# FFN product kept in PSUM, low parts on one engine, units of the FFN in a new order

## The chip, the cores and the metric

One core of one Trainium2 chip runs the whole kernel. The metric is the time of one execution on the device in microseconds, lower is better. The engines are TensorE (PE, matmuls; PEld its weight loads), VectorE (DVE), ScalarE (ACT), GpSimd (POOL) and SyncE (SP, which issues the DMAs).

## The reference

One layer of cross attention and a mixture-of-experts FFN, over x of 4 x 256 x 128 and a context of 4 x 512 x 128, 16 heads of 8.

```python
x = x + _L0_xattn_ref(ctx, ctx, _layernorm(x), mask, W_out, b_out)
x = x + _L0_ffn_ref(_layernorm(x), gate_w, gate_bias, w1, w2, w3, sw1, sw2, sw3)
# in _L0_ffn_ref:
scores = softmax(xt @ gate_w.T)
_, indices = top_k(scores + gate_bias, 2)         # 8 experts, the two best
combine = one-hot of indices, weighted by their scores
y = sum over e of _mlp(xt, w1[e], w2[e], w3[e]) * combine[:, e:e+1]
z = _mlp(xt, sw1, sw2, sw3)                       # the shared expert
# _mlp(x, w1, w2, w3) = (silu(x @ w1.T) * (x @ w3.T)) @ w2.T, 256 inner channels
```

## The kernel before, in words

Attention runs over 16 steps (4 blocks of 256 tokens, 4 groups of heads) of four tiles each; it ends at about 149 us, and the FFN of the first three blocks' tokens is prepared while it runs. The FFN computes all nine experts for all 1024 tokens, in 18 units: one expert (0 is the shared one, 1 to 8 are routed) and one half of 512 tokens. `UNITS` lists them; unit v uses buffer v % 2 of everything that is double. Every fp32 product is done as three matmuls on a high part (rounded to fp32r) and a low part (what the rounding left): `three`, line 1101 to 1106.

A unit runs through five engines' steps:
- PE `h1(v)`: 6 matmuls into PSUM banks 0 and 1; waits for silu(v-1), which empties these banks.
- PE `h3(v)`: 6 matmuls into banks 2, 3 or 4, 5.
- ACT `silu(v)` (L475) from PSUM into the SBUF buffer `sil[v % 2]`.
- POOL `scale(v)` (L704), routed units alone: `sil` times the router's weight of each token, in place. The weights come by DMA (`load_cb`) from a DRAM copy, `comb`, that `store_comb(half)` writes once the router has run for that half.
- DVE `gate_unit(v)` (L904): the product of `sil` and h3 into an SBUF buffer `gat[v % 2]`.
- ACT `gate_high(v)` (L482): the high part of the product, into `g_p[v % 2][0]` (named g_p for even units, k_st for odd ones).
- DVE `gate_low(v)` (L909): the low part; that of unit 0 is on POOL (L710).
- PE `down(v)`: 6 matmuls that add the unit's output into banks 6 or 7 (y), two units later (LAG).

The last two units (CUT and LAST) do the DVE and ACT steps in two halves (L942, L946, L508, L514). Experts 0 to 4 have their weights split beforehand. Those of 5 to 8 are split inside the loop, where `split_behind(v)` says: `w_high` on ACT (L430) and `w_low` on POOL (L642), into the slots of experts 1 to 4 once these are done.

Each engine runs its instructions in the written order; semaphores join them (`sil_ok`, `scaled_ok`, `gat_ok`, `gh_ok`, `gl_ok` count the steps above, `y_ok` the down products). At the FFN's beginning the last block still has to pass the output projection (wout), the second layer norm (POOL: vareps L530, rstd L532; DVE: xhat L748), its transposition (xT), the copies xn2 and its high part on ACT (L420, L422) and low part on DVE (L921, `xl_ok`), the router (`route_scores`, `route_exp`, `route_weights` L825 to L840) and `cwT`, the transposed weights, which ACT copies (L411) for `store_comb(1)`. Units of the second half need `xl_ok`, and their scaling the stored weights. The order of this work is written out by hand on each engine. Within the loop ACT issues silu(v), then gate_high(v-1), then w_high.

## Time and profile before

| | before |
|---|---|
| times of three runs, us | 242.84, 245.4, 246.0 (median 245.4) |
| the profiled execution | 245.6 us, of which the span of instructions 243.8 us |
| TensorE busy | 215.5 us (88%), mean granted clock 0.972 |
| VectorE, ScalarE, GpSimd busy | 173.3 us (71%), 145.1 us (59%), 138.4 us (57%) |
| DMA | 15.72 MB, 64 GB/s over the span |

The span reaches from the first to the last instruction. The timeline merges equal instructions that follow each other (x6: six of them); a bracket gives the idle time before and what ended it. The granted clock is given as a share of 2.4 GHz.

### The profile page before, as it was taken

The numbers are of one execution on the slowest core, as the hardware profiler recorded it, in microseconds if no ns is written. First come the engines' busy times: TensorE is split into PE (matmuls) and PEld (weight loads), VectorE is DVE, ScalarE is ACT, GpSimd is POOL, SyncE is SP. The second block draws the span as 40 slices with busy tenths as digits, with TensorE's granted clock in tenths as the row PEclk, the third lists the DMA queues.
The fourth block names the chain that finished last, engine by engine and source line by source line (L and its number), as shares of the span: only waits on it lengthen the run. The fifth ranks groups of instructions, "written<-read, shape, count | busy, mean of one in ns | idle before, by whom it ended". The sixth has DMA issues, their size and how long they took to land.

```text
span 243.8 us, 4702 instructions
## 1 busy us (share of the span) xinstructions
PE 215.5 (88%) x1734; PEld 135.7 (56%) x1734; DVE 173.3 (71%) x413; ACT 145.1 (59%) x179; POOL 138.4 (57%) x209
## 2 busy tenths in 40 slices
PE   0496999999999999999999998679499999999993
PEld 0252554555455545555554545558368888778771
DVE  5789876888668786787679711659954676877784
ACT  4562667777577766776757867365133646646541
POOL 6874884866827686507214720842606679788520
PEclk9996899999999999999999999979979999999999
DMA  6348910460002710000200004200006241511002
GB/s 179 106 82 193 344 54 3 86 131 0 5 3 65 147 49 3 0 3 3 67 0 3 0 14 141 87 3 0 0 6 206 72 140 26 165 61 43 3 0 86
DMA packets 12231, 15.72 MB, mean 64 GB/s; under 512 B 1264, under 2 KB 7472, under 8 KB 12208
## 3 DMA queue, kind: packets, MB, share of 16 engines
q1 hardware_dynamic: 11680, 15.15, 22.4%
q8 instruction: 14, 0.23, 0.4%
q10 hardware_dynamic: 528, 0.26, 0.4%
q14 instruction: 9, 0.07, 0.1%
HBM read 12.49 MB, written 0.56 MB: 54 GB/s over the span
## 4 chain that ended last, share of the span: by engine, by line
PE 58%; DVE 22%; issue 8%; ACT 8%; DMA 2%; POOL 1%; DVEq 0%; POOLq 0%
PE ps L1105 14%; PE ps L1090 12%; PE ps L1077 12%; PE ps L1035 8%; DVE junk L772 8%; PE ps L1068 4%; DVE prob L904 4%; DVE k_st L909 2%; PE ps L990 2%; PE ps L982 2%; DMA vN<-in_ctx 2%; PE ps L1099 1%; ACT k_st L482 1%; ACT g_p L482 1%; ACT prob L457 1%
## 5 line engine op out<-in xcount | busy, mean ns | idle before, releaser
L772 DVE CUSTOM_DVE_ANT_0 junk<-ps,mask_b 128x512 bf16<-128x512 f32 x128 | 82.2, 686 | 20.8 <-PE ps L1035 17.6
L457 ACT ACTIVATE prob<-ps 128x1024 f32<-128x1024 f32 x64 | 65.4, 1025 | 37.4 <-PE ps L1077 37.4
L704 POOL TENSOR_TENSOR prob<-prob 128x1024 f32<-128x1024 f32 x16 | 38.8, 2425 | 37.4 <-ACT prob L475 27.7
L1035 PE MATMUL ps<-k_st,q_st 51*128 51x512 bf16 x128 | 42.3, 406 | 5.3 <-DVE rmax L772 1.2
L1068 PE MATMUL ps<-q_st,k_st 51*128 51x256 bf16 x256 | 41.0, 279 | 0.0
L1077 PE MATMUL ps<-identb,mask_b 128*128 128x256 bf16 x256 | 39.9, 280 | 0.0
L1090 PE MATMUL ps<-prob,v_st 128*32 128x256 f32 x512 | 34.1, 385 | 0.7 <-DVE o_nat L785 0.7
L1105 PE MATMUL ps<-xn_p,w_p 128*128 128x512 f32 x120 | 32.1, 414 | 0.3 <-ACT cwT L411 0.3
L1077 PEld LDWEIGHTS ps<-identb,mask_b 128*128 128x128 bf16 x256 | 20.1, 99 | 15.9 <-issue 14.2
L475 ACT ACTIVATE prob<-ps 128x1024 f32<-128x1024 f32 x17 | 17.5, 1028 | 15.8 <-PE ps L1105 15.8
L1105 PEld LDWEIGHTS ps<-xn_p,w_p 128*128 128x128 f32 x120 | 22.9, 196 | 6.5 <-ACT cwT L411 1.0
L611 POOL CAST q_wide<-rmax 128x8 bf16<-128x8 f32 x16 | 4.7, 293 | 37.4 <-DVE rmax L772 37.4
L1035 PEld LDWEIGHTS ps<-k_st,q_st 51*128 51x128 bf16 x128 | 11.6, 95 | 24.6 <-issue 13.0
L1105 PE MATMUL ps<-xn_p,k_st 128*128 128x512 f32 x96 | 23.9, 397 | 0.0
L909 DVE TENSOR_TENSOR k_st<-prob,k_st 128x1024 fp32r<-128x1024 f32 x8 | 17.2, 2155 | 8.0 <-ACT k_st L482 8.0
L904 DVE TENSOR_TENSOR prob<-prob,ps 128x1024 f32<-128x1024 f32 x16 | 19.3, 1209 | 2.6 <-POOL prob L704 2.6
L1090 PEld LDWEIGHTS ps<-prob,v_st 128*32 128x32 f32 x512 | 13.7, 109 | 12.6 <-issue 5.6
L1105 PEld LDWEIGHTS ps<-xn_p,k_st 128*128 128x128 f32 x96 | 17.9, 188 | 4.2
L482 ACT CAST k_st<-prob 128x1024 fp32r<-128x1024 f32 x8 | 8.4, 1047 | 12.7 <-DVE prob L904 12.7
L909 DVE TENSOR_TENSOR g_p<-prob,g_p 128x1024 fp32r<-128x1024 f32 x7 | 9.4, 1347 | 8.2 <-ACT g_p L482 8.2
L1068 PEld LDWEIGHTS ps<-q_st,k_st 51*128 51x128 bf16 x256 | 13.4, 95 | 2.0 <-issue 1.4
L482 ACT CAST g_p<-prob 128x1024 fp32r<-128x1024 f32 x8 | 8.4, 1046 | 8.5 <-DVE prob L904 8.5
(122 smaller groups left out, 315.3 us busy)
## 6 DMA issues: line engine op xcount, KB each, us to landing
prob<-comb_dram SPq DMA_DIRECT2D x16, 256.0 KB, 3.2
w_raw<-in_ffn SPq DMA_DIRECT2D x9, 384.0 KB, 4.6
k_st<-k_part SPq DMA_DIRECT2D x36, 64.0 KB
mask_i<-in_mask SPq DMA_DIRECT2D x4, 512.0 KB, 4.9
vN<-in_ctx SPq DMA_DIRECT2D x1, 768.0 KB, 8.0
kT<-in_ctxT SPq DMA_DIRECT2D x1, 512.0 KB, 8.8
xs<-in_x SPq DMA_DIRECT2D x1, 384.0 KB, 6.0
vN<-in_ctx ACTq DMA_DIRECT2D x1, 256.0 KB, 3.7
```

Of the source, the lines that this page charges most:

```text
L457: nc.scalar.activation(prob[n % 2][:, u].rearrange("p j q -> p (j q)"), ps[:, bank:bank + 2, :].rearrange("p a q -> p (a q)"), ACT.Exp, sc ...
L475: nc.scalar.activation(sil[v % 2], ps[:, H1(v):H1(v) + MT, :].rearrange("p m t -> p (m t)"), ACT.Silu).then_inc(sil_ok, 1)
L482: nc.scalar.copy(g_p[v % 2][0].rearrange("p m t -> p (m t)"), gat[v % 2]).then_inc(gh_ok, 1)
L704: G.tensor_tensor(s, s, cb[k % 3].unsqueeze(1).broadcast_to([P, MT, HALF]), ALU.mult).then_inc(scaled_ok, 1)
L772: V.tensor_tensor_reduce(out=junk[:, c, :], in0=ps[:, max_bank(n, w, c), :], in1=mask_b[:, QT * b + t, :], scale=1.0, scalar=LOWEST, op0=A ...
L904: V.tensor_tensor(gat[v % 2], sil[v % 2], ps[:, bank:bank + MT, :].rearrange("p m t -> p (m t)"), ALU.mult).then_inc(gat_ok, 1)
L909: V.tensor_tensor(g_p[v % 2][1].rearrange("p m t -> p (m t)"), gat[v % 2], g_p[v % 2][0].bitcast(F32).rearrange("p m t -> p (m t)"), ALU.s ...
L1035: T.matmul(ps[:, max_bank(n, w, c), :], rows(q_st, b, c)[:, 2 * g + i, P * t:P * (t + 1)], rows(k_st, b, c)[:, 2 * g + i, :], start=True, ...
L1068: T.matmul(ps[:, 2 * (u % 2) + c, SQ * i:SQ * (i + 1)], rows(k_st, b, c)[:, 2 * g + i, P * u:P * (u + 1)], rows(q_st, b, c)[:, 2 * g + i, ...
L1077: ins = T.matmul(out[:, :, P * t:P * (t + 1)], mask_b[:, QT * b + t, P * u:P * (u + 1)], identb[:], start=False, stop=(t == QT - 1), skip_ ...
L1090: ins = T.matmul(ps[32 * j:32 * j + 32, PVB, 0:SQ], v_st[:, n % GROUPS, u, j, :], prob[n % 2][:, u, j, :], start=(u == 0), stop=(u == KT - 1),
L1105: ins = T.matmul(ps[:, bank, :], lhs[a], rhs[b], start=start and k == 0, stop=stop and k == 2, skip_group_check=True)
```

## The change

The product no longer has a buffer in SBUF. `gate_unit` writes it over h3 in PSUM (`product(v)`); the high part is copied from there, and the low part reads it there. So `h3(v)` waits for the low part of unit v-2 (`gl_ok`) and not for its product (`gat_ok`). All low parts are on VectorE. The shared expert's second half moves from the last place to unit 5, so the last unit is (8, 1), a routed one, whose scaling VectorE does in halves (semaphore `last_scaled`). The weights of experts 5 to 8 are split behind units 8, 10, 12, 14 instead of 7, 9, 11, 13. The beginning is written in another order on every engine, and in the loop ScalarE issues silu(v), then gate_high(v).

```diff
--- before.py
+++ after.py
@@ -65,8 +65,8 @@
 
 
 W_SLOTS = 5
-UNITS = ([(e, 0) for e in range(W_SLOTS)] + [(e, 1) for e in range(1, W_SLOTS)]
-         + [(e, h) for e in range(W_SLOTS, E + 1) for h in range(NHALF)] + [(0, 1)])
+UNITS = ([(e, 0) for e in range(W_SLOTS)] + [(e, 1) for e in range(W_SLOTS)]
+         + [(e, h) for e in range(W_SLOTS, E + 1) for h in range(NHALF)])
 LAST = len(UNITS) - 1
 CUT = LAST - 1
 LAG = 2
@@ -81,10 +81,13 @@
     return sum(e > 0 for e, _ in UNITS[:v])
 
 
+PAIRED = 2 * W_SLOTS - 2
+
+
 def split_behind(v):
 
-    e = W_SLOTS + (v - W_SLOTS - LAG) // 2
-    return e if v >= W_SLOTS + LAG and (v - W_SLOTS - LAG) % 2 == 0 and e <= E else None
+    e = W_SLOTS + (v - PAIRED) // 2
+    return e if v >= PAIRED and (v - PAIRED) % 2 == 0 and e <= E else None
 
 
 def gated(v, m=MT - 1):
@@ -181,7 +184,6 @@
             return prob[0][:, i].rearrange("p j q -> p (j q)")
 
         sil = [reuse(0), reuse(1)]
-        gat = [reuse(2), reuse(3)]
         k_wide = prob[1][:].rearrange("p k j q -> p (k j q)").bitcast(BF16)[:, 0:KT * HEADS * RG].rearrange(
             "p (k h w) -> p k h w", k=KT, h=HEADS)
         cb = [prob[1][:, i, 0:HALF // SQ].rearrange("p j q -> p (j q)") for i in range(3)]
@@ -237,12 +239,19 @@
         w_in = sems("w_in")
         wh_ok, wl_ok = sem("wh_ok"), sem("wl_ok")
         h1_ok, h3_ok, sil_ok, scaled_ok = sem("h1_ok"), sem("h3_ok"), sem("sil_ok"), sem("scaled_ok")
-        gat_ok, gh_ok, gl0_ok, gl_ok, y_ok, ot_ok, out_done = (
-            sem("gat_ok"), sem("gh_ok"), sem("gl0_ok"), sem("gl_ok"), sem("y_ok"), sem("ot_ok"), sem("out_done"))
+        gat_ok, gh_ok, gl_ok, y_ok, ot_ok, out_done = (
+            sem("gat_ok"), sem("gh_ok"), sem("gl_ok"), sem("y_ok"), sem("ot_ok"), sem("out_done"))
+
+        last_scaled = sem("last_scaled")
 
         def low_ready(v, m=MT - 1):
 
-            return (gl_ok, gated(v, m) - 1) if v else (gl0_ok, 1)
+            return gl_ok, gated(v, m)
+
+
+        def product(v):
+
+            return ps[:, H3[v % 2]:H3[v % 2] + MT, :].rearrange("p m t -> p (m t)")
 
 
 
@@ -349,7 +358,7 @@
             for v in range(1, W_SLOTS):
                 load_cb(v)
             store_comb(1)
-            for v in range(W_SLOTS, LAST):
+            for v in range(W_SLOTS + 1, LAST + 1):
                 load_cb(v)
                 if split_behind(v) and split_behind(v) < E:
                     load_w(split_behind(v) + 1)
@@ -479,33 +488,37 @@
                 act.wait_ge(gat_ok, v + 1)
                 if v >= 2:
                     act.wait_ge(y_ok, v - 1)
-                nc.scalar.copy(g_p[v % 2][0].rearrange("p m t -> p (m t)"), gat[v % 2]).then_inc(gh_ok, 1)
+                nc.scalar.copy(g_p[v % 2][0].rearrange("p m t -> p (m t)"), product(v)).then_inc(gh_ok, 1)
 
             pv_copy(STEPS - 1)
             silu(0)
             oT_copy(B - 1)
             silu(1)
             gate_high(0)
+            x_copy(B - 1)
+            silu(2)
             gate_high(1)
-            silu(2)
-            x_copy(B - 1)
             route_exp(1)
+            gate_high(2)
             silu(3)
-            gate_high(2)
+            gate_high(3)
             silu(4)
-            gate_high(3)
+            gate_high(4)
             cwT_copy(1)
-            for v in range(5, LAST):
+            silu(5)
+            gate_high(5)
+            for v in range(6, CUT):
                 silu(v)
-                gate_high(v - 1)
+                gate_high(v)
                 if split_behind(v):
                     w_high(split_behind(v))
+            silu(CUT)
 
             def gate_high_tile(v, m):
                 act.wait_ge(gat_ok, gated(v, m))
                 if m == 0:
                     act.wait_ge(y_ok, v - 1)
-                nc.scalar.copy(g_p[v % 2][0][:, m, :], gat[v % 2][:, HALF * m:HALF * (m + 1)]).then_inc(gh_ok, 1)
+                nc.scalar.copy(g_p[v % 2][0][:, m, :], ps[:, H3[v % 2] + m, :]).then_inc(gh_ok, 1)
 
             for m in range(MT):
                 gate_high_tile(CUT, m)
@@ -704,16 +717,10 @@
                 G.tensor_tensor(s, s, cb[k % 3].unsqueeze(1).broadcast_to([P, MT, HALF]), ALU.mult
                                 ).then_inc(scaled_ok, 1)
 
-            scale(1)
             deviation(1, B - 1)
-            pool.wait_ge(gh_ok, 1)
-            G.tensor_tensor(g_p[0][1].rearrange("p m t -> p (m t)"), gat[0],
-                            g_p[0][0].bitcast(F32).rearrange("p m t -> p (m t)"), ALU.subtract).then_inc(gl0_ok, 1)
-            scale(2)
-            scale(3)
-            scale(4)
-            for v in range(5, LAST):
-                scale(v)
+            for v in range(1, LAST):
+                if UNITS[v][0]:
+                    scale(v)
                 if split_behind(v):
                     w_low(split_behind(v))
 
@@ -898,15 +905,11 @@
                     dve.wait_ge(scaled_ok, routed(v + 1))
                 else:
                     dve.wait_ge(sil_ok, v + 1)
-                if v >= 2:
-                    dve.wait_ge(*low_ready(v - 2))
-                bank = H3[v % 2]
-                V.tensor_tensor(gat[v % 2], sil[v % 2], ps[:, bank:bank + MT, :].rearrange("p m t -> p (m t)"),
-                                ALU.mult).then_inc(gat_ok, 1)
+                V.tensor_tensor(product(v), sil[v % 2], product(v), ALU.mult).then_inc(gat_ok, 1)
 
             def gate_low(v):
                 dve.wait_ge(gh_ok, v + 1)
-                V.tensor_tensor(g_p[v % 2][1].rearrange("p m t -> p (m t)"), gat[v % 2],
+                V.tensor_tensor(g_p[v % 2][1].rearrange("p m t -> p (m t)"), product(v),
                                 g_p[v % 2][0].bitcast(F32).rearrange("p m t -> p (m t)"),
                                 ALU.subtract).then_inc(gl_ok, 1)
 
@@ -914,36 +917,39 @@
             stats(1, B - 1)
             gate_unit(0)
             center(1, B - 1)
-            gate_unit(1)
+            gate_low(0)
             c = slice(SQ * (B - 1), SQ * B)
             dve.wait_ge(xn2_ok, B)
             dve.wait_ge(xh_ok, B)
             V.tensor_tensor(xn2_p[1][:, c], xn2[:, c], xn2_p[0][:, c].bitcast(F32), ALU.subtract).then_inc(xl_ok, 1)
-            gate_low(1)
+            gate_unit(1)
             gate_copy(B - 1)
             route_scores(1)
+            gate_low(1)
             gate_unit(2)
+            gate_low(2)
             route_weights(1)
-            gate_low(2)
-            gate_unit(3)
-            gate_low(3)
-            for v in range(4, CUT):
+            for v in range(3, CUT):
                 gate_unit(v)
                 gate_low(v)
             for v in range(CUT, LAST + 1):
                 tiles = [slice(HALF * m, HALF * (m + 1)) for m in range(MT)]
-                dve.wait_ge(h3_ok, v + 1)
-                dve.wait_ge(*low_ready(v - 2))
                 for m in range(MT):
+                    own = sil[v % 2][:, tiles[m]]
+                    bank = ps[:, H3[v % 2] + m, :]
                     if v == LAST:
+                        k = routed(v)
+                        dve.wait_ge(cb_in[k % 3], 16 * (k // 3 + 1))
                         dve.wait_ge(sil_ok, LAST + m + 1)
+                        V.tensor_tensor(own, own, cb[k % 3], ALU.mult).then_inc(last_scaled, 1)
+                        dve.wait_ge(last_scaled, m + 1)
                     else:
                         dve.wait_ge(scaled_ok, routed(v + 1))
-                    V.tensor_tensor(gat[v % 2][:, tiles[m]], sil[v % 2][:, tiles[m]], ps[:, H3[v % 2] + m, :],
-                                    ALU.mult).then_inc(gat_ok, 1)
+                    dve.wait_ge(h3_ok, v + 1)
+                    V.tensor_tensor(bank, own, bank, ALU.mult).then_inc(gat_ok, 1)
                 for m in range(MT):
                     dve.wait_ge(gh_ok, gated(v, m))
-                    V.tensor_tensor(g_p[v % 2][1][:, m, :], gat[v % 2][:, tiles[m]],
+                    V.tensor_tensor(g_p[v % 2][1][:, m, :], ps[:, H3[v % 2] + m, :],
                                     g_p[v % 2][0][:, m, :].bitcast(F32), ALU.subtract).then_inc(gl_ok, 1)
             for c, y_there in OUTPUTS:
                 dve.wait_ge(y_ok, y_there)
@@ -1163,7 +1169,7 @@
             def h3(v, tiles=range(MT)):
                 h = UNITS[v][1]
                 if v >= 2:
-                    pe.wait_ge(gat_ok, v - 1)
+                    pe.wait_ge(*low_ready(v - 2))
                 elif v == 1:
                     pe.wait_ge(sil_ok, 1)
                 else:
@@ -1201,28 +1207,17 @@
             h3(1)
             h1(2)
             misc_op("xT", last)
+            misc_op("gate", last)
             h3(2)
-            misc_op("gate", last)
             pe.wait_ge(on_ok, STEPS)
             down(0)
-            h1(3)
-            down(1)
-            h3(3)
-            h1(4)
-            h3(4)
-            down(2)
-            misc_op("cwT", 1)
-            misc_free(len(misc_all))
-            h1(5)
-            down(3)
-            h3(5)
-            for v in range(6, len(UNITS) + LAG):
-                if v < LAST:
+            for v in range(3, len(UNITS) + LAG):
+                if v <= LAST:
                     h1(v)
                     h3(v)
-                if v == LAST:
-                    h3(v)
-                    h1(v)
+                if v == W_SLOTS:
+                    misc_op("cwT", 1)
+                    misc_free(len(misc_all))
                 down(v - LAG)
```

ScalarE's order where the loop of units begins, before. L411 is `cwT_copy(1)`, each L475 a silu (the first one that of unit 5), each L482 a high part; g_p0_0 is the buffer of even units, k_st3 that of odd ones.

```order
L411 COPY cwT<-ps 32x128 [waits comb_out,misc_written]
L475 ACTIVATE prob0<-ps 128x1024 [waits gat_ok,h1_ok]
L482 CAST g_p0_0<-prob0 128x1024 [waits y_ok,gat_ok]
L475 ACTIVATE prob0<-ps 128x1024 [waits gat_ok,h1_ok]
L482 CAST k_st3<-prob0 128x1024 [waits y_ok,gat_ok]
L475 ACTIVATE prob0<-ps 128x1024 [waits gat_ok,h1_ok]
```

The same place after the change (L420 is `cwT_copy(1)`, L484 silu, L491 the high part).

```order
L420 COPY cwT<-ps 32x128 [waits comb_out,misc_written]
L484 ACTIVATE prob0<-ps 128x1024 [waits gat_ok,h1_ok]
L491 CAST k_st3<-ps 128x1024 [waits y_ok,gat_ok]
L484 ACTIVATE prob0<-ps 128x1024 [waits gat_ok,h1_ok]
L491 CAST g_p0_0<-ps 128x1024 [waits y_ok,gat_ok]
L484 ACTIVATE prob0<-ps 128x1024 [waits gat_ok,h1_ok]
```

Behind silu of unit 5 there stood the high part of unit 4 (g_p0_0); now it is that of unit 5 (k_st3), read from ps.

VectorE where the FFN begins, before, from the product of unit 0 to that of unit 2: L904 are products, L748 xhat of the last block, L921 the low part of xn2, L909 a low part, L796 to L818 the router's start.

```order
L904 TENSOR_TENSOR prob0<-prob0,ps 128x1024 [waits sil_ok,h3_ok]
L748 TENSOR_SCALAR xhat1<-x1,mv1,rstd1 128x128 [waits rstd_ok1]
L748 TENSOR_SCALAR xhat1<-x1,mv1,rstd1 128x128
L904 TENSOR_TENSOR prob0<-prob0,ps 128x1024 [waits scaled_ok,h3_ok]
L921 TENSOR_TENSOR xn2_p1<-xn2,xn2_p0 128x256 [waits xh_ok,xn2_ok]
L909 TENSOR_TENSOR k_st3<-prob0,k_st3 128x1024 [waits gh_ok]
L796 COPY lg<-ps 128x16 [waits misc_written]
L817 TENSOR_REDUCE r1<-lg 128x4 [waits lg_ok]
L818 TENSOR_TENSOR ex<-lg,r1 128x32 [waits r_chain]
L904 TENSOR_TENSOR prob0<-prob0,ps 128x1024 [waits gl0_ok,scaled_ok,h3_ok]
```

The same after (L908 products, L755 xhat, L912 low parts, L924 xn2's low part, L803 to L825 the router).

```order
L908 TENSOR_TENSOR ps<-prob0,ps 128x1024 [waits sil_ok,h3_ok]
L755 TENSOR_SCALAR xhat1<-x1,mv1,rstd1 128x128 [waits rstd_ok1]
L755 TENSOR_SCALAR xhat1<-x1,mv1,rstd1 128x128
L912 TENSOR_TENSOR g_p0_1<-ps,g_p0_0 128x1024 [waits gh_ok]
L924 TENSOR_TENSOR xn2_p1<-xn2,xn2_p0 128x256 [waits xh_ok,xn2_ok]
L908 TENSOR_TENSOR ps<-prob0,ps 128x1024 [waits scaled_ok,h3_ok]
L803 COPY lg<-ps 128x16 [waits misc_written]
L824 TENSOR_REDUCE r1<-lg 128x4 [waits lg_ok]
L825 TENSOR_TENSOR ex<-lg,r1 128x32 [waits r_chain]
L912 TENSOR_TENSOR k_st3<-ps,k_st3 128x1024 [waits gh_ok]
L908 TENSOR_TENSOR ps<-prob0,ps 128x1024 [waits scaled_ok,h3_ok]
L912 TENSOR_TENSOR g_p0_1<-ps,g_p0_0 128x1024 [waits gh_ok]
```

The low parts of units 0 and 2 have come in ahead of xn2's low part and of the router's weights (L832 on, which stand next); the product of unit 1 stands behind xn2's low part.

GpSimd at the same place, before (L704 scaling, L530 and L532 the last block's rstd, L710 the low part of unit 0).

```order
L704 TENSOR_TENSOR prob0<-prob0,prob1 128x1024 [waits sil_ok,cb_in0]
L530 TENSOR_SCALAR vareps1<-mv1 128x2 [waits stat_ok1]
L532 TENSOR_TENSOR rstd1<-vareps1,mhalf 128x2 [waits eps_ok1]
L710 TENSOR_TENSOR g_p0_1<-prob0,g_p0_0 128x1024 [waits gh_ok]
L704 TENSOR_TENSOR prob0<-prob0,prob1 128x1024 [waits sil_ok,cb_in1]
```

GpSimd after (L717 scaling, L543 and L545 rstd).

```order
L543 TENSOR_SCALAR vareps1<-mv1 128x2 [waits stat_ok1]
L545 TENSOR_TENSOR rstd1<-vareps1,mhalf 128x2 [waits eps_ok1]
L717 TENSOR_TENSOR prob0<-prob0,prob1 128x1024 [waits sil_ok,cb_in0]
L717 TENSOR_TENSOR prob0<-prob0,prob1 128x1024 [waits sil_ok,cb_in1]
```

The last block's rstd now stands ahead of the first scaling, and the low part of unit 0 is gone.

## Rows read from the trace of the kernel before

**Rows 1.** The page: the span, and busy tenths of PE in 40 equal slices.

```profile
span 243.8 us, 4702 instructions
PE   0496999999999999999999998679499999999993
```

**Rows 2.** Timeline of PE: start us, us, engine, line, operation, tiles, count [idle before].

```profile
159.65 0.64 PE L1004 MATMUL ps<-cs,xhat 128*128 128x128 f32 x2 [2.95 <-DVE xhat L748]
...
176.60 2.82 PE L1105 MATMUL ps<-g_p,w_p 128*128 128x512 f32 x6 [3.38 <-DVE g_p L909]
...
179.98 1.75 PE L1105 MATMUL ps<-xn_p,w_p 128*128 128x512 f32 x6 [0.34 <-ACT cwT L411]
...
188.53 2.96 PE L1105 MATMUL ps<-xn_p,k_st 128*128 128x512 f32 x12
191.33 1.55 PE L1105 MATMUL ps<-k_st,w_p 128*128 128x512 f32 x6
...
222.22 1.54 PE L1105 MATMUL ps<-g_p,w_p 128*128 128x512 f32 x6
...
226.57 1.64 PE L1105 MATMUL ps<-k_st 128*128 128x512 f32 x6
```

**Rows 3.** Groups of 180 to 240 us: count, busy us, mean ns, idle before.

```profile
L704 POOL TENSOR_TENSOR prob<-prob 128x1024 f32<-128x1024 f32 x12 | 29.0, 2418 | 17.6 <-DMA prob<-comb_dram 9.7 <-ACT prob L475 7.9
...
L904 DVE TENSOR_TENSOR prob<-prob,ps 128x1024 f32<-128x1024 f32 x12 | 14.5, 1210 | 2.6 <-POOL prob L704 2.6
```

**Rows 4.** Timeline of ACT: cwT copy, high parts, silu, w_high.

```profile
179.67 0.25 ACT L411 COPY cwT<-ps 32x128 f32<-32x128 f32 x1 [0.91 <-PE ps L1014]
...
188.79 1.05 ACT L482 CAST k_st<-prob 128x1024 fp32r<-128x1024 f32 x1 [1.83 <-DVE prob L904]
190.13 1.03 ACT L475 ACTIVATE prob<-ps 128x1024 f32<-128x1024 f32 x1 [0.28 <-PE ps L1105]
192.27 1.05 ACT L482 CAST g_p<-prob 128x1024 fp32r<-128x1024 f32 x1 [1.11 <-DVE prob L904]
193.22 0.83 ACT L430 CAST w_p<-w_raw 128x768 fp32r<-128x768 f32 x1
...
229.65 1.03 ACT L475 ACTIVATE prob<-ps 128x1024 f32<-128x1024 f32 x1 [0.92 <-PE ps L1105]
```

**Rows 5.** Timeline of DVE: xhat, a product, low parts, the last halves.

```profile
156.90 2.61 DVE L748 TENSOR_SCALAR xhat<-x,mv,rstd 128x128 f32<-128x128 f32 x2 [1.33 <-POOL rstd L532]
...
187.54 1.22 DVE L904 TENSOR_TENSOR prob<-prob,ps 128x1024 f32<-128x1024 f32 x1 [2.56 <-POOL prob L704]
189.88 1.23 DVE L909 TENSOR_TENSOR k_st<-prob,k_st 128x1024 fp32r<-128x1024 f32 x1 [1.12 <-ACT k_st L482]
...
223.59 2.92 DVE L909 TENSOR_TENSOR k_st<-prob,k_st 128x1024 fp32r<-128x1024 f32 x1 [1.12 <-ACT k_st L482]
...
238.17 1.29 DVE L946 TENSOR_TENSOR k_st<-prob,k_st 128x512 fp32r<-128x512 f32 x2
```

**Rows 6.** Timeline of POOL: low part of unit 0, scalings, w_low.

```profile
156.83 2.34 POOL L710 TENSOR_TENSOR g_p<-prob,g_p 128x1024 fp32r<-128x1024 f32 x1
...
185.06 4.77 POOL L704 TENSOR_TENSOR prob<-prob 128x1024 f32<-128x1024 f32 x2 [9.69 <-DMA prob<-comb_dram]
191.30 2.40 POOL L704 TENSOR_TENSOR prob<-prob 128x1024 f32<-128x1024 f32 x1 [1.47 <-ACT prob L475]
194.13 2.37 POOL L642 TENSOR_TENSOR w_p<-w_raw,w_p 128x768 fp32r<-128x768 f32 x1 [0.43 <-ACT w_p L430]
...
212.27 2.17 POOL L642 TENSOR_TENSOR k_st<-w_raw,k_st 128x768 fp32r<-128x768 f32 x1 [0.76 <-ACT k_st L430]
214.39 2.40 POOL L704 TENSOR_TENSOR prob<-prob 128x1024 f32<-128x1024 f32 x1
```

**Rows 7.** Windows: span, busy us of PE, PEld, DVE, ACT, POOL, then PEclk, DMA.

```profile
160.00:162.00 2.00, 2.00 (x7) 1.61 (x6) 0.63 (x1) 1.33 (x2) 0.00 (x0) 0.50 0.00 0
...
178.00:180.00 2.00, 1.66 (x6) 0.78 (x4) 1.21 (x2) 1.01 (x2) 0.00 (x0) 0.50 0.00 0
180.00:182.00 2.00, 2.00 (x8) 1.67 (x9) 1.15 (x2) 0.24 (x1) 0.00 (x0) 0.96 0.03 8
```

## The prediction, made before the result was known

> **What bounds the kernel now.** I began with the page's span and its 40 slices [rows 1]: TensorE (PE) has a busy digit of 9 nearly everywhere, with two dips (6, 7 in the slices from 152 to 165 us and 4 in that from 171 to 177 us), both where the FFN begins. Its timeline [rows 2] shows why: 2.95 us waiting for the normalised last block (xhat), 3.38 us waiting for a low part. After 179.98 us it runs without a real pause: `h1` and `h3` of one unit (x12) and the down product of the unit two back (x6) repeat, 222.22, 226.57. A group of six matmuls takes 1.40 us (188.53 to 191.33 for twelve is 2.80), so a unit needs 4.2 us of PE at full clock, and the silu rows of units 7 and 16 (190.13 and 229.65 us [rows 4]) stand 39.5 us apart for nine units: 4.39 each. So PE sets the pace of the FFN; the other three engines have slack. Of the whole program only the first 30 us of the FFN and the last 10 offer anything to gain. The groups of instructions [rows 3] and ScalarE's timeline [rows 4] give the durations: scaling on POOL 2.42 us, the product 1.21, silu 1.03, the cast to the high part 1.05.
>
> **The ring that the change closes.** For each routed unit the order of dependence is silu (ScalarE, ACT), scaling by the router's weight (POOL), product (VectorE, DVE), high part (ACT), low part (DVE). Before, ACT issues `silu(v)` and then `gate_high(v-1)`: it looks at the result of unit v only after silu(v+1), so two units are in flight. The changed program issues `silu(v)`, then `gate_high(v)`: the order excerpt behind cwT shows the cast into k_st3 (odd units) where the cast into g_p0 (even) was. ACT executes in order, so silu(v+1) stands behind gate_high(v), which waits for product(v), which waits for scale(v), which waits for silu(v). That is a ring, whose period no idle engine can shorten. Start to start, from unhindered handoffs:
> silu to scale 1.17 us (190.13 to 191.30 [rows 4, 6]); scale to product 2.48 (185.06 to 187.54 [rows 5, 6]); product to high part 1.25 (187.54 to 188.79 [rows 4, 5]); high part to ACT's next instruction 0.95 (192.27 to 193.22 [rows 4]). Sum 5.85 us against PE's 4.2. From here PE waits 1.65 us in each unit and the ring is the bound.
>
> **Weight splits enter the ring.** Experts 5 to 8 have their weights split in the loop, now behind units 8, 10, 12 and 14, between gate_high(v) and silu(v+1). w_high delays ACT; then POOL starts w_low 0.91 us after w_high's start (193.22 to 194.13) and holds it 2.12 us (212.27 to 214.39 [rows 4, 6]), with scale(v+1) queued behind. From the high part: 0.95 + 0.91 + 2.12 = 3.98 us to the next scale instead of 0.95 + 1.17 = 2.12. Extra 1.86 us, four times: 7.4. Before, both lay in slack. Behind scale(v+1) queue product(v+1), gate_high(v+1) and silu(v+2), and then h1(v+3) on PE.
> Silu(7) to silu(16): 9 x 5.85 + 7.4 = 60.1 us, against 39.5 before: **+20.6**.
>
> **The beginning, worked through to silu(7).** POOL now does vareps and rstd ahead of scale(1): rstd is ready at about 155.5 instead of 156.86. VectorE's xhat then collides with scale(1) as it did with the low part at 156.83 [rows 5, 6] (xhat took 2.61 us, of which only 0.34 lay behind the end of the POOL instruction at 159.17), so xhat ends at about 155.5 + 2.41 + 0.33 = 158.3, not 159.5. x_copy no longer stands behind gate_high(1) and silu(2): xn2 is there at 159.1, its low part (xl_ok) at 160.0. Product(1) ends at 161.2, high(1) 162.3, low(1) 163.5, product(2) 164.7, high(2) 165.8, low(2) 167.0, now ahead of route_weights, so the 3.38 us wait before down(2) goes. What is late next: silu(3) stands behind high(2) and its table load of 1.28 us, and ends at 168.1. Scale(3) on POOL (to 170.6) blocks the two-input steps of route_weights, which ends at 172.4 and has product(3) behind it: 173.6. High(3) 174.7, silu(4) 175.8, scale(4) 178.2, product(4) 179.4, high(4) 180.5. Only then can ACT do cwT_copy(1), for which PE waits in front of down(3): before it ran at 179.67, now at 180.5. Silu(5) 181.8, product(5) 183.1, high(5) 184.2, silu(6) 185.2. The router weights landed 5.39 us behind the copy (179.67 to 185.06), so at 185.9: scale(6) to 188.3, product(6), high(6), and silu(7) starts at **190.6**, against 190.13. The whole gain at the start is given back by then: **+0.5**. If PE stands still about 3 us again near 156 to 160 and 173 to 176, its clock drops to 1.2 GHz for some 3.4 us each time as in [rows 7]; the first lies before a wait for silu(3), the second may add 0.5.
>
> **The end.** From silu(16) to the end of the span it takes 243.8 - 229.65 = 14.15 us now. After the change: silu(16) at 250.7, scale(16) to 254.3, two half products to 255.6, high parts to 256.3, silu(17) in halves to 257.3. The last unit is routed, so VectorE scales each half itself: two more instructions of 0.69 us (taken from the half-size L946 row, 1.29 for two that overlap a little [rows 5]) ahead of the products; last product 259.65, last high part 260.3, last low part 261.0. From the end of the last low part (239.46) to the span's end was 4.35 us: 265.3. So 14.6 us, **+0.5**.
>
> **Edits at nothing.** POOL loses low(0) (2.34 us), which DVE takes at 158.3 us, where it would wait. The product in PSUM: no row has VectorE writing there. L904 reads one operand from PSUM and takes 1.21 us, L909 unhindered with all in SBUF 1.23 (189.88 [rows 5]); I take 1.21. Bounds: 1.03, the shortest pass over 1024 elements in these rows (the silu), and 2.42 if reading and writing PSUM alternate. ACT reads PSUM in silu in 1.03 and SBUF in the cast in 1.05 [rows 4]: no difference. Low parts that read PSUM should no longer lose to POOL (L909 took 2.92 us at 223.59 [rows 5]), which frees DVE time that the ring does not need, since the low part is outside it. h3(v) now waits for low(v-2), not product(v-2): low(v-2) ends 7.1 us behind silu(v-2), h3(v) is issued no earlier than 5.85 + 1.03 + 1.4 = 8.3 behind it. Covered by 1.2 us; uncovered, PE would lose the difference but has 1.65 to spare.
> The Trainium skill ("Perfetto Trace Analysis", Optimizing Scalar/DVE Operations) gives VectorE about 60 ns of access overhead on SBUF and 125 on PSUM, and ScalarE 93 and 51. As an estimate from that page the period would be about 0.02 us longer and the sum 0.2 us more; the rows of this trace show no such difference, and the sum goes by them.
>
> **Sum.** Profiled span 243.8 + 0.5 + 20.6 + 0.5 = 265.4. The profiled execution was 245.6 us long with a span of 243.8, so 1.8 us lie outside: 267.2. Its time is within 0.2 of the shown median of 245.4. I predict 267 us.
>
> **Rivals.**
> *Not slower: PE stays the bound.* The start's relief and unblocked low parts then count, some 2 us: 243. This needs the ring to be under 4.2 us, that is a POOL scaling under 0.75 us instead of 2.40; all twelve behind 180 us average 2.42 (L704 [rows 3]), and the one at 191.30 took 2.40 [rows 6]. Chance 3%.
> *A shorter ring,* if PSUM operands shorten product and cast or handoffs overlap, 0.6 to 1.3 us per unit: 255 to 261. Nothing in the rows speaks for it. 4%.
> *VectorE pays twice in PSUM.* 1.21 us more on each of about 12 products in the ring: +14.5, 281. 6%.
> *PE's clock.* Waits of 1.65 us, and about 3.5 at a split, come in every unit, and the two waits of 2.95 and 3.38 us were followed by 1.2 GHz [rows 7]. At that level a unit costs 8.4 us, more than the ring. If it held all through, silu(7) to silu(16) would be 75.6 us: 283. Against it: in both cases the clock came back while PE worked on; a drop inside one burst lengthens 4.2 us by 1.7 to 5.9, and h1(v+1) is due only 4.8 us behind silu(v), with 2.8 needed. So isolated drops are hidden. 5%.
> *Forecast,* ring as computed: 262 to 273, 82%.
>
> **How the numbers follow.** The range 261 to 277 holds the forecast and part of either dear rival (a product of up to 2.0 us). A change under 2% (4.9 us) could hardly be told from none. Slower by over 2%: all but the first rival, 96%; within 2%: 3%; faster: 1%.
>
> **What would show it.** In the profile after: PE idle before h1 with ScalarE's silu as the releaser, about 1.7 us in each unit, more behind splits; silu starts 5.85 us apart, 7.7 across a split; the chain of waits made of silu, POOL scaling, product, cast; low parts at 1.2 us without the 2.9 ones; the head level with before at silu(7). Wrong if PE runs through from 180 us, if the product in PSUM exceeds 1.3 us, or if the clock row shows long stretches below 1.

## The result, and the profile after

The changed kernel takes 266.72 us (median of 4 runs, 266.22 to 267.57), the kernel before 244.41 us (4 runs, 242.84 to 246.0): a ratio of 1.0912, 95% interval 1.0847 to 1.0977. It is slower by 9%; 267 us was forecast. The profiled execution has a span of 264.6 us (265.4 forecast). In all rounds the times of the kernel before fall into two groups, near 243.3 and 245.7 us, so a difference of under 1% against it is uncertain, and the ratios leave out one run of 334.08 us of e5_early_cwT and one of 669.25 us of e6_psum_in_before.

The page after, as in [rows 1]. PE's busy digits, 9 in nearly every slice of the FFN before, are now 6 or 7 in most.

```profile
span 264.6 us, 4706 instructions
PE   0588999999999999999999968969976666688682
```

Groups of instructions with the columns of [rows 3], here of the whole span: DVE's product now waits for the scaling 32.6 us in all (2.6 before), ACT's high parts for the product 30.4 and 28.1 us (12.7 and 8.5 before).

```profile
L717 POOL TENSOR_TENSOR prob<-prob 128x1024 f32<-128x1024 f32 x15 | 36.1, 2405 | 42.0 <-ACT prob L484 34.2
L908 DVE TENSOR_TENSOR ps<-prob,ps 128x1024 f32<-128x1024 f32 x16 | 19.6, 1226 | 32.6 <-POOL prob L717 32.6
...
L491 ACT CAST k_st<-ps 128x1024 fp32r<-128x1024 f32 x8 | 8.1, 1013 | 30.4 <-DVE ps L908 30.4
...
L491 ACT CAST g_p<-ps 128x1024 fp32r<-128x1024 f32 x8 | 8.1, 1014 | 28.1 <-DVE ps L908 28.1
```

ScalarE's timeline after, units 7 to 9 and unit 16, as in [rows 4].

```profile
191.07 1.03 ACT L484 ACTIVATE prob<-ps 128x1024 f32<-128x1024 f32 x1
196.01 1.01 ACT L491 CAST k_st<-ps 128x1024 fp32r<-128x1024 f32 x1 [3.91 <-DVE ps L908]
196.92 1.03 ACT L484 ACTIVATE prob<-ps 128x1024 f32<-128x1024 f32 x1
201.86 1.01 ACT L491 CAST g_p<-ps 128x1024 fp32r<-128x1024 f32 x1 [3.91 <-DVE ps L908]
202.77 0.83 ACT L439 CAST w_p<-w_raw 128x768 fp32r<-128x768 f32 x1
203.50 1.03 ACT L484 ACTIVATE prob<-ps 128x1024 f32<-128x1024 f32 x1
...
250.02 1.03 ACT L484 ACTIVATE prob<-ps 128x1024 f32<-128x1024 f32 x1
```

From silu(7) to silu(8) it is 5.85 us: between them ScalarE does one high part of 1.01 us, for which it waited 3.91 us. The partners in the ring, GpSimd and VectorE, in the same stretch ([rows 5, 6] before):

```profile
192.24 2.40 POOL L717 TENSOR_TENSOR prob<-prob 128x1024 f32<-128x1024 f32 x1 [3.45 <-ACT prob L484]
...
203.68 1.80 POOL L655 TENSOR_TENSOR w_p<-w_raw,w_p 128x768 fp32r<-128x768 f32 x1 [3.19 <-ACT w_p L439]
205.44 2.40 POOL L717 TENSOR_TENSOR prob<-prob 128x1024 f32<-128x1024 f32 x1
```

```profile
194.75 1.23 DVE L908 TENSOR_TENSOR ps<-prob,ps 128x1024 f32<-128x1024 f32 x1 [2.31 <-POOL prob L717]
197.05 1.23 DVE L912 TENSOR_TENSOR k_st<-ps,k_st 128x1024 fp32r<-128x1024 f32 x1 [1.08 <-ACT k_st L491]
```

Silu 191.07, scaling 192.24, product 194.75, high part 196.01, silu 196.92: 1.17, 2.51, 1.26, 0.91 us. TensorE's timeline shows who waits, as in [rows 2]:

```profile
198.09 3.03 PE L1111 MATMUL ps<-xn_p,k_st 128*128 128x512 f32 x12 [1.43 <-ACT prob L484]
200.96 1.57 PE L1111 MATMUL ps<-k_st,w_p 128*128 128x512 f32 x6
205.54 3.06 PE L1111 MATMUL ps<-xn_p,w_p 128*128 128x512 f32 x12 [3.01 <-POOL w_p L655]
...
211.66 3.05 PE L1111 MATMUL ps<-xn_p,w_p 128*128 128x512 f32 x12 [1.65 <-ACT prob L484]
```

The 20.8 us between the two spans (264.6 and 243.8): the FFN up to silu(7) takes 0.9 us more (191.07 against 190.13), silu(7) to silu(16) 58.95 against 39.52, +19.4; from silu(16) to the end 14.58 against 14.15, +0.4.

### The profile page after: what moved, and what is told of

It reads as the page before. It is cut to its first block, busy times and chain, and to the rows that moved or that the text cites. A ratio compares the mean times of both kernels' runs of the same rounds, so it can differ in the third digit from the quotient of the medians.

```text
span 264.6 us, 4706 instructions
## 1 busy us (share of the span) xinstructions
PE 220.6 (83%) x1734; PEld 138.1 (52%) x1734; DVE 166.6 (63%) x416; ACT 143.7 (54%) x179; POOL 131.1 (50%) x207
## 4 chain that ended last, share of the span: by engine, by line
PE 60%; DVE 18%; ACT 8%; issue 6%; POOL 5%; DMA 1%; POOLq 1%; DVEq 0%; ACTq 0%
PE ps L1111 19%; PE ps L1096 11%; PE ps L1083 11%; PE ps L1041 8%; DVE junk L779 7%; PE ps L1074 4%; ACT prob L484 3%; DVE ps L908 2%; PE ps L996 2%; POOL prob L717 2%; PE ps L988 2%; DMA vN<-in_ctx 1%; POOL w_p L655 1%; PE ps L1105 1%; DVE xhat L755 1%
## 5 line engine op out<-in xcount | busy, mean ns | idle before, releaser
L779 DVE CUSTOM_DVE_ANT_0 junk<-ps,mask_b 128x512 bf16<-128x512 f32 x128 | 82.3, 687 | 20.8 <-PE ps L1041 17.5
L717 POOL TENSOR_TENSOR prob<-prob 128x1024 f32<-128x1024 f32 x15 | 36.1, 2405 | 42.0 <-ACT prob L484 34.2
L1111 PE MATMUL ps<-xn_p,w_p 128*128 128x512 f32 x120 | 33.8, 431 | 11.2 <-POOL w_p L655 6.0
L908 DVE TENSOR_TENSOR ps<-prob,ps 128x1024 f32<-128x1024 f32 x16 | 19.6, 1226 | 32.6 <-POOL prob L717 32.6
L1083 PE MATMUL ps<-identb,mask_b 128*128 128x256 bf16 x256 | 39.9, 279 | 0.0
L1111 PEld LDWEIGHTS ps<-xn_p,w_p 128*128 128x128 f32 x120 | 23.7, 205 | 18.8 <-POOL w_p L655 6.9
L1111 PE MATMUL ps<-xn_p,k_st 128*128 128x512 f32 x96 | 26.6, 430 | 7.5 <-POOL k_st L655 4.8
L1111 PEld LDWEIGHTS ps<-xn_p,k_st 128*128 128x128 f32 x96 | 19.2, 205 | 13.6 <-POOL k_st L655 5.6
L491 ACT CAST k_st<-ps 128x1024 fp32r<-128x1024 f32 x8 | 8.1, 1013 | 30.4 <-DVE ps L908 30.4
L491 ACT CAST g_p<-ps 128x1024 fp32r<-128x1024 f32 x8 | 8.1, 1014 | 28.1 <-DVE ps L908 28.1
L484 ACT ACTIVATE prob<-ps 128x1024 f32<-128x1024 f32 x17 | 17.5, 1030 | 0.0
L912 DVE TENSOR_TENSOR g_p<-ps,g_p 128x1024 fp32r<-128x1024 f32 x8 | 9.8, 1223 | 7.6 <-ACT g_p L491 7.6
L912 DVE TENSOR_TENSOR k_st<-ps,k_st 128x1024 fp32r<-128x1024 f32 x8 | 9.8, 1223 | 7.6 <-ACT k_st L491 7.6
```

The source lines that it names most:

```text
L484: nc.scalar.activation(sil[v % 2], ps[:, H1(v):H1(v) + MT, :].rearrange("p m t -> p (m t)"), ACT.Silu).then_inc(sil_ok, 1)
L491: nc.scalar.copy(g_p[v % 2][0].rearrange("p m t -> p (m t)"), product(v)).then_inc(gh_ok, 1)
L717: G.tensor_tensor(s, s, cb[k % 3].unsqueeze(1).broadcast_to([P, MT, HALF]), ALU.mult).then_inc(scaled_ok, 1)
L779: V.tensor_tensor_reduce(out=junk[:, c, :], in0=ps[:, max_bank(n, w, c), :], in1=mask_b[:, QT * b + t, :], scale=1.0, scalar=LOWEST, op0=A ...
L908: V.tensor_tensor(product(v), sil[v % 2], product(v), ALU.mult).then_inc(gat_ok, 1)
L912: V.tensor_tensor(g_p[v % 2][1].rearrange("p m t -> p (m t)"), product(v), g_p[v % 2][0].bitcast(F32).rearrange("p m t -> p (m t)"), ALU.s ...
```

## The experiments

**e1_lag.** ScalarE's loop alone goes back to the old lag; product in PSUM, unit order and beginning stay.

```diff
             silu(5)
-            gate_high(5)
-            for v in range(6, CUT):
+            for v in range(6, CUT + 1):
                 silu(v)
-                gate_high(v)
+                gate_high(v - 1)
                 if split_behind(v):
                     w_high(split_behind(v))
-            silu(CUT)
```

> The changed kernel with one thing undone: in ScalarE's loop each high part stands one unit later again, silu(v) then gate_high(v-1). Ring theory: the period of 5.85 us from silu to silu disappears, TensorE sets the pace again at 4.2 to 4.3 us per unit, silu(7) to silu(16) falls from 58.95 us to about 39, and the time to 243 to 248 us. Rival, the product in PSUM (its access, or h3 waiting for the low part of two units back) is what costs: then the time stays above 255 us.

Measured: 244.15 us, ratio to before 0.9997 (0.9961 to 1.0033), in the expected range. One moved instruction per unit takes the whole loss away. No gain over before is left, though; where that of the new beginning went is the matter of e5_early_cwT. TensorE is busy through the loop; windows, with the columns of [rows 7]: after, then e1_lag.

```profile
191.00:250.00 59.00, 43.67 (x172) 32.80 (x170) 22.08 (x18) 20.42 (x23) 28.59 (x13) 0.94 0.17 51
```

```profile
184.00:228.00 44.00, 44.00 (x195) 35.67 (x194) 24.07 (x21) 22.56 (x24) 31.23 (x14) 1.00 0.33 99
```

**e2_ring_in_before.** The reverse: the kernel before, with the new order of ScalarE's loop alone.

```diff
-            for v in range(5, LAST):
+            gate_high(4)
+            for v in range(5, CUT):
                 silu(v)
-                gate_high(v - 1)
+                gate_high(v)
                 if split_behind(v):
                     w_high(split_behind(v))
+            silu(CUT)
```

> The kernel before with one thing changed: in ScalarE's loop silu(v), then gate_high(v); the product stays in SBUF, the unit order and the beginning are as before. Ring theory: period 5.85 us from unit 6 on and 1.5 to 1.9 us more at each of four splits, so silu(16) starts near 255 us and the time is 268 to 274 us. PSUM rival: 244 to 250 us.

Measured: 270.05 us, ratio 1.1009 (1.0903 to 1.1115), with the product in SBUF, as expected. Its ScalarE keeps the same ring, silu to silu 5.91 us:

```profile
189.79 1.02 ACT L475 ACTIVATE prob<-ps 128x1024 f32<-128x1024 f32 x1
194.75 1.05 ACT L482 CAST g_p<-prob 128x1024 fp32r<-128x1024 f32 x1 [3.94 <-DVE prob L906]
195.70 1.02 ACT L475 ACTIVATE prob<-ps 128x1024 f32<-128x1024 f32 x1
```

So the order alone brings the loss, and e1_lag shows that without it there is none. The product in PSUM has no part in it. The ring is even 0.06 us longer with it in SBUF: 5.91 us against 5.85.

**e3_half_scale.** The changed kernel with a shorter member of the ring: GpSimd scales 512 of 1024 columns, so the other half of each unit goes without the router's weight.

```diff
-                s = sil[v % 2].rearrange("p (m t) -> p m t", m=MT)
-                G.tensor_tensor(s, s, cb[k % 3].unsqueeze(1).broadcast_to([P, MT, HALF]), ALU.mult
-                                ).then_inc(scaled_ok, 1)
+                s = sil[v % 2][:, 0:HALF]
+                G.tensor_tensor(s, s, cb[k % 3], ALU.mult).then_inc(scaled_ok, 1)
```

> The changed kernel with GpSimd's scaling only on the first half of each unit's silu (the router's weight is left out of the other half), so that it takes about 1.2 instead of 2.4 us. Ring theory: each period falls by that 1.2 us, 5.85 to 4.65 us, nine periods between silu(7) and silu(16) and three or four scalings more outside: 251 to 254 us. If the ring isn't the bound (TensorE's clock, PSUM), 264 us or more.

Measured: 250.61 us, 16.1 us less than the changed kernel and 0.4 below the expected range. The scaling takes 1.29 us instead of 2.40, and silu(7) to silu(8) 4.72 us instead of 5.85: the period falls by what the member falls. The nine periods up to silu(16) give 9.9 us of the 16.1, the end 1.2. Counted from silu(0), silu(7) comes 5.0 us earlier (34.9 us against 39.9), so more scalings of the beginning lie on the path than the expectation had. That VectorE's, ScalarE's and TensorE's own work does not change shows the ring, not an engine's load.

```profile
186.34 1.03 ACT L484 ACTIVATE prob<-ps 128x1024 f32<-128x1024 f32 x1
190.15 1.01 ACT L491 CAST k_st<-ps 128x1024 fp32r<-128x1024 f32 x1 [2.78 <-DVE ps L907]
191.06 1.03 ACT L484 ACTIVATE prob<-ps 128x1024 f32<-128x1024 f32 x1
```

**e4_split_in_slack.** The changed kernel with w_high where ScalarE waits anyway.

```diff
             for v in range(6, CUT):
                 silu(v)
-                gate_high(v)
                 if split_behind(v):
                     w_high(split_behind(v))
+                gate_high(v)
```

> The changed kernel with w_high issued between silu(v) and gate_high(v), where ScalarE waits 3.9 us, instead of behind gate_high(v). Ring theory: the extra 1.5 to 1.9 us at each of four splits goes, all periods are 5.85 us, 6 to 7 us less: 260 to 261 us. If the splits' cost was rather TensorE's wait for w_low (3.0 us shown before four units), about the same gain would come only if w_low lands earlier too; if neither matters, 266 us.

Measured: 261.37 us, 0.4 above the expected range. Silu(7) to silu(16) takes 53.0 us (192.33 to 245.34) where it was 58.95: 5.9 us less, the four splits' price of 1.5 us each. The total fell by 5.3 us; in the traced execution silu(7) came 1.3 us later than in that of the changed kernel, since its attention had ended 1.5 us later (silu(0) at 152.72 against 151.21). Its timeline around the first split:

```profile
198.17 1.03 ACT L484 ACTIVATE prob<-ps 128x1024 f32<-128x1024 f32 x1
199.09 0.83 ACT L439 CAST w_p<-w_raw 128x768 fp32r<-128x768 f32 x1
203.11 1.01 ACT L491 CAST g_p<-ps 128x1024 fp32r<-128x1024 f32 x1 [3.19 <-DVE ps L908]
204.02 1.03 ACT L484 ACTIVATE prob<-ps 128x1024 f32<-128x1024 f32 x1
```

The copy lies in the wait for the product (3.19 us are left of 3.91), and silu(8) to silu(9) is 5.85 us.

**e6_psum_in_before.** One part of the change alone: product in PSUM, all low parts on VectorE, in the kernel before with all its orders. In outline:

```diff
-                V.tensor_tensor(gat[v % 2], sil[v % 2], ps[:, bank:bank + MT, :]..., ALU.mult)
+                V.tensor_tensor(product(v), sil[v % 2], product(v), ALU.mult).then_inc(gat_ok, 1)
...
             center(1, B - 1)
+            gate_low(0)
             gate_unit(1)
...
-                    pe.wait_ge(gat_ok, v - 1)
+                    pe.wait_ge(*low_ready(v - 2))
```

> The kernel before with the product in PSUM and all low parts on VectorE, everything else (unit order, ScalarE's order, beginning) as before. If reading and writing PSUM costs what SBUF does, the loop keeps 4.2 us per unit and loses the 0.1 us gaps at odd units (1 us less), while h3(4) now waits for low(2) behind the router's weights (about 1.4 us more): 244 to 246 us. Rival, PSUM costs VectorE twice: products above 2 us, but since TensorE is the bound still below 250 us; the product's row tells (1.2 or 2.4 us).

Measured: 243.25 us, ratio 0.9893 (0.9845 to 0.9941), and in a second round of runs 0.9956 (0.992 to 0.9993). By these ratios this part gains, between 0.1 and 1.5%, where 244 to 246 us was expected; against the lower group of the kernel before it does not. In the trace the gain lies at the beginning. From wout (the output projection) to silu(7) it takes 34.7 us (152.58 to 187.27), before 37.6 (152.52 to 190.13). The first 2.0 us of that come up to xT, for xhat, which took 2.61 us beside GpSimd's low part, now takes 0.60:

```profile
156.95 0.60 DVE L748 TENSOR_SCALAR xhat<-x,mv,rstd 128x128 f32<-128x128 f32 x2 [1.30 <-POOL rstd L535]
```

From silu(7) to the end it is 54.1 us against 53.7: `h3` now waits for a low part, and TensorE stands for that of unit 5:

```profile
188.46 1.67 PE L1101 MATMUL ps<-xn_p,k_st 128*128 128x512 f32 x6 [1.23 <-DVE k_st L905]
```

The groups of 180 to 240 us show what PSUM costs and gives:

```profile
L901 DVE TENSOR_TENSOR ps<-prob,ps 128x1024 f32<-128x1024 f32 x11 | 13.5, 1228 | 6.9 <-POOL prob L707 6.9
...
L905 DVE TENSOR_TENSOR k_st<-ps,k_st 128x1024 fp32r<-128x1024 f32 x6 | 7.3, 1225 | 8.7 <-ACT k_st L485 8.7
```

Writing into PSUM costs 0.02 us (1.228 us against 1.210 [rows 3]), and the low parts all take 1.225, none 2.9 as at 223.59 [rows 5].

**e7_scale_first.** The kernel of e1_lag with the new order on GpSimd undone.

```diff
-            deviation(1, B - 1)
-            for v in range(1, LAST):
+            scale(1)
+            deviation(1, B - 1)
+            for v in range(2, LAST):
```

> The kernel of e1_lag with one part of the new beginning undone: GpSimd scales unit 1 before it makes the last block's rstd. Forecast of my working: xhat is ready 1.2 us or less later than in e1_lag (no low part of unit 0 on GpSimd now blocks it, so the delay may be under 1 us), and later waits swallow it: 244 to 245.5 us. If the beginning is a chain without slack, 1.2 us more than e1_lag.

Measured: 244.51 us, ratio 0.9956 (0.9916 to 0.9997), not told apart from e1_lag. But the expectation had the sign wrong. VectorE's xhat in e1_lag, then in e7_scale_first:

```profile
156.32 2.64 DVE L753 TENSOR_SCALAR xhat<-x,mv,rstd 128x128 f32<-128x128 f32 x2
```

```profile
157.45 0.60 DVE L754 TENSOR_SCALAR xhat<-x,mv,rstd 128x128 f32<-128x128 f32 x2 [1.30 <-POOL rstd L543]
```

With the new order xhat (156.32) starts earlier, collides with the scaling and takes 2.64 us; with the old one it starts later and takes 0.60. From wout to xT it is 5.89 us (153.21 to 159.10) in e1_lag and 5.11 (153.08 to 158.19) here: the new order costs 0.8 us up to xT. In these two traces nothing of it is left at silu(7), 36.6 us behind wout in both.

**e5_early_cwT.** The kernel of e1_lag, with cwT out of the way.

```diff
             silu(3)
+            cwT_copy(1)
             gate_high(3)
             silu(4)
             gate_high(4)
-            cwT_copy(1)
...
-                if v == W_SLOTS:
+                if v == W_SLOTS - 1:
                     misc_op("cwT", 1)
+                if v - LAG == W_SLOTS:
                     misc_free(len(misc_all))
```

> The kernel of e1_lag (the changed kernel with the high part one unit later in ScalarE's loop), and the router's transposed weights taken out of the way: TensorE makes cwT ahead of down(2), ScalarE copies it behind silu(3) instead of behind gate_high(4), and TensorE waits for that copy only ahead of down(5), the first to write its bank. In e1_lag TensorE stood 1.82 us for the copy, and the first scaling of the second half waited for the weights' DMA. Theory that this wait ate the gain of the new beginning: 1.8 us less than e1_lag, 242 to 243 us, below the kernel before by 0.5 to 1%. Rival, the next wait (product 3 behind the router's weights) takes its place: 244 us as e1_lag.

Measured: 243.45 us, ratio 0.9918 (0.9889 to 0.9947). The ratio is as expected (the time is 0.5 us above the range of 242 to 243), the way there only in part. TensorE in e1_lag, then in e5_early_cwT:

```profile
182.46 1.67 PE L1109 MATMUL ps<-k_st 128*128 128x512 f32 x6 [1.82 <-ACT cwT L420]
```

```profile
183.05 3.04 PE L1109 MATMUL ps<-xn_p,w_p 128*128 128x512 f32 x12 [1.43 <-ACT prob L484]
```

The wait for the copy is gone, and 1.43 us of it come back at the next group, h1(6) (183.05), which waits for silu(5) behind gate_high(4). That is the same ring, still closed for units 3 and 4, where e1_lag and e5 keep the new order.

**e8_cwT_and_scale_first, e9_psum_alone_again.** Both mends together (e5 and e7), beside the kernel of e6 on the same chip.

> The kernel of e5_early_cwT with GpSimd scaling unit 1 ahead of the last block's rstd, as in e7_scale_first. There xhat's transposition came 0.8 us earlier behind the output projection (5.1 instead of 5.9 us), since no GpSimd instruction lay beside VectorE's xhat. If the beginning is a chain without slack up to silu(5), the 0.8 us come through: ratio to the kernel before 0.988 to 0.990 where e5_early_cwT had 0.992. Rival, they are swallowed by the wait for the router's weights or by the clock: 0.992 again.

> The kernel of e6_psum_in_before once more, beside e8 on the same chip, to rank the two: it had a ratio of 0.989 (0.985 to 0.994) to the kernel before. If the rest of the change (unit order, routed unit last, new beginning) is worth something once ScalarE's order is mended, e8 is at or below it; if it is worth nothing or costs, e8 is above it by up to 0.3%.

Measured: e8 242.35 us, ratio 0.9925 (0.9888 to 0.9961); e9 243.46 us, ratio 0.9956 (0.992 to 0.9993). E8's ratio is the one that the rival had named (0.992), not the expected 0.988 to 0.990, but these ratios hang on how the kernel before falls into its two groups. The traces show it more directly: from wout to silu(7) it is 34.5 us in e8 (151.74 to 186.25) and 35.3 in e5 (153.65 to 188.93), so the 0.8 us of e7 come through.

Side by side, twelve runs each on the same chip, e8 and e9 can be told apart although their ratios overlap: e8's mean is 1.0 us lower (95% interval 0.5 to 1.5). So the rest of the change, with its two mends, is worth about 0.4% beyond the product in PSUM. The traces place it behind silu(7): from there to the end it is 53.2 us in e8 (of a span of 239.4) and 54.0 in e9 (187.61 to 241.6). In e9, as in e6, TensorE stands for the low part of unit 5 (1.05 us at 188.63), whose scaling waits for the router's weights; in e8 unit 5 is the shared expert's, which needs none, and TensorE has no such wait. That the unit order is what gains is a reading of the traces; no run has it alone, nor the routed last unit.

## Why the prediction was right, and where not

**The ring.** Forecast 5.85 us per unit, measured 5.85; the four handoffs, read from places of the trace before where nothing hindered them, came out within 0.04 us of 1.17, 2.48, 1.25 and 0.95. e2_ring_in_before shows that it is enough, e1_lag that without it there is no loss, e3_half_scale that its length follows its members. That the sum came out to the hundredth is luck in part: errors of +0.03, +0.01 and -0.04 cancel.

**The splits: mis-sized.** Term: extra 1.86 us, four times, 7.4. Measured: silu(8) to silu(10) 13.56 us, silu(10) to silu(12) 13.20, the two other pairs 13.15 and 13.19, against 11.7 for two plain periods: 1.86, 1.5, 1.45, 1.5, together 6.3. The first pair holds a product (unit 9, at 208.31) that starts 0.36 us later behind its scaling than the others; the same unit is late by as much in e3_half_scale and e4_split_in_slack, and nothing in the rows says why. The 2.12 us for w_low came from rows beside which VectorE did a low part with both inputs in SBUF. With the low part in PSUM w_low takes 1.80; in e2_ring_in_before, product in SBUF, 2.11:

```profile
202.51 2.11 POOL L644 TENSOR_TENSOR w_p<-w_raw,w_p 128x768 fp32r<-128x768 f32 x1 [3.20 <-ACT w_p L430]
```

I had named the collision for the low parts and not carried it over to GpSimd's side.

**The beginning: +0.5 us forecast, +0.9 measured, one step wrong and one left out.** Silu(7) was forecast at 190.6 and stands at 191.07. The chain is late from low(1) on, which ends at 164.25 and not at 163.5. The router's L825 stands ahead of it, and beside scale(2) on GpSimd it takes 1.49 us; before, it took 0.19. The forecast had put it at nothing:

```profile
161.63 1.49 DVE L825 TENSOR_TENSOR ex<-lg,r 128x32 f32<-128x32 f32 x1
```

The step "rstd is ready at about 155.5 instead of 156.86" was told as part of why xhat comes earlier (158.3 forecast; xT starts at 158.54). e7_scale_first shows that this order costs 0.8 us up to xT. The gain over before comes from the low part of unit 0 leaving GpSimd: from wout to xT it is 7.13 us before (152.52 to 159.65), 5.12 in e6_psum_in_before (152.58 to 157.70), which keeps the old order, and 5.90 in the changed kernel (152.64 to 158.54). What is late next was named rightly: silu(3) behind its table load (167.75 to 168.78), product(3) behind the router's weights, TensorE's wait of 2.18 us at 176.20. The second drop of the clock came too (0.50 from 178 to 180 us, as in [rows 7]).

**The end.** 14.6 us forecast from silu(16), 14.58 measured.

**The sum.** The span was forecast at 265.4 us and is 264.6: loop and splits were 1.2 us too high, the beginning 0.4 too low, and these partly cancel. That 267 us stands beside a median of 266.72 is luck in part, too: the sum started from an execution of the kernel before of 245.6 us, whose median turned out at 244.41.

**Edits at nothing.** Product 1.226 us (1.21 taken), low part 1.223, cast 1.01. ScalarE's cast is 0.03 us faster from PSUM than from SBUF (1.013 against 1.047), VectorE's product 0.02 us longer (1.226 against 1.209). The Trainium skill ("Perfetto Trace Analysis", Optimizing Scalar/DVE Operations) has these two signs, with 0.04 and 0.065 us; here they nearly cancel within the period. The wait of `h3` for the low part was covered, as argued: low(7) ends 7.21 us behind silu(7) (7.1 forecast).

**The rivals.** PE stays the bound: no, it idles before `h1` in nearly each unit of the loop. A shorter ring: no, 5.85 us. VectorE pays twice in PSUM: no. The clock did fall inside the loop, once; windows of the profile after:

```profile
232.00:234.00 2.00, 1.71 (x4) 1.42 (x5) 0.00 (x0) 0.00 (x0) 2.00 (x2) 0.50 0.00 0
234.00:236.00 2.00, 2.00 (x6) 1.52 (x6) 1.23 (x1) 0.08 (x1) 0.56 (x1) 0.50 0.12 43
236.00:238.00 2.00, 2.00 (x6) 1.52 (x5) 1.03 (x1) 1.87 (x2) 0.00 (x0) 0.50 0.26 88
```

```profile
232.29 5.49 PE L1111 MATMUL ps<-xn_p,k_st 128*128 128x512 f32 x12 [3.00 <-POOL k_st L655]
```

For at least these 6 us TensorE ran at 1.2 GHz, after a wait of 3.00 us; twelve matmuls took 5.49 us instead of 3.04. Two other waits as long, 3.01 us (up to 205.54) and 3.03 us (up to 219.10), left the granted clock at 1.00. The silus beside it stayed 6.58 us apart (230.25, 236.83), as in the pair before (217.06, 223.68: 6.62). The drop lay in TensorE's slack, as argued, though it was about twice as long as the 3.4 us that I had taken. That a drop is always free is not shown: the four runs have mean granted clocks of 0.942 to 0.974, and the one with the lowest is the longest (267.57 us against 266.22).

**Not foreseen.** At the splits TensorE waits for w_low (3.01 us at 205.54), not for silu: the expert split behind unit 8 is already used by unit 10. It costs nothing while the ring binds, since silu(10) starts at 210.48 and h1(10) has long ended. In e1_lag, where splitting stands behind another unit's high part, it is not seen.

## What to carry to other kernels

On an engine that runs in order, look at which unit's result each wait asks for. If an engine issues step A of a unit, then step D of the same unit, and D depends on A through other engines, all handoffs between them add up to the period, whatever the engines' loads; one unit of lag between A and D breaks it. Add up that ring from unhindered handoffs and compare it with the busy time of the engine that sets the pace (here 5.85 against 4.2 us). Work that is moved into such a ring lengthens it (here by 1.5 us for each split), and costs nothing a few instructions earlier, where the engine waits (e4_split_in_slack).

## What the runs showed of the hardware that was not expected

GpSimd and VectorE slow each other in both directions. GpSimd's two-input instruction on 768 columns takes 1.80 us when VectorE's neighbour has one operand in PSUM, 2.11 to 2.17 beside one with both in SBUF (212.27 [rows 6], and e2_ring_in_before), and once 2.83 (202.96 in the trace before). And a start that is earlier can end later: counted from wout, xhat began 1.3 us earlier in e1_lag than in e7_scale_first and ended 0.8 us later.
